# Summing the gate/up weights on VectorE alone, through three buffers

## The diff under test

VectorE sums all 128 tiles, 40, 12, 48 and 28 by stage, through three buffers instead of two; ScalarE's buffer, its loads and its 80 half sums go. In stage one VectorE takes two or three tiles in turn per layer-norm tile, in stage two one in each of the last 12 of 16 units, in stage three three per head, and in stage four 28 in a row.

```diff
--- before.py
+++ after.py
@@ -120,11 +120,9 @@
 I16 = mybir.dt.int16
 NVA = 129
 
-
-PPV = [0, 32, 40, 72, 88]
-PPA = [0, 32, 40, 72, 80]
-NPV = 2
-NSUM = PPV[-1] + PPA[-1]
+PPV = [0, 40, 52, 100, 128]
+NPV = 3
+NSUM = PPV[-1]
 
 
 def build_nc():
@@ -187,10 +185,8 @@
 
     ppes = es.enter_context(ExitStack())
     s_plv = [sem(f"s_plv{i}") for i in range(NPV)]
-    s_pla = sem("s_pla")
-    s_ppv, s_ppa = sem("s_ppv"), sem("s_ppa")
+    s_ppv = sem("s_ppv")
     pp_v = [_sb(ppes, nc, f"ppv{i}", [128, 2048]) for i in range(NPV)]
-    pp_a = _sb(ppes, nc, "ppa", [128, 2048])
 
     def pp_load_v(s, n):
         if n >= NPV:
@@ -202,21 +198,6 @@
         v.wait_ge(s_plv[n % NPV], 16 * (n // NPV + 1))
         v.reduce_sum(ppcol[:, n:n + 1], pp_v[n % NPV][:], axis=AX.X,
                      apply_absolute_value=True).then_inc(s_ppv, 1)
-
-    def pp_load_a(a, n):
-        if n:
-            a.wait_ge(s_ppa, 2 * n)
-        k = PPV[-1] + n
-        a.dma_start(out=pp_a[:], in_=dram["wgu"][128 * k:128 * (k + 1), :]).then_inc(s_pla, 16)
-
-    def pp_sum_a(a, m):
-
-        half = pp_a[:, 1024 * (m % 2):1024 * (m % 2 + 1)]
-        a.wait_ge(s_pla, 16 * (m // 2 + 1))
-        k = PPV[-1] + m
-        a.activation(half, half, AF.Abs, accum_out=ppcol[:, k:k + 1]).then_inc(s_ppa, 1)
-        if m % 2 and m + 1 < PPA[-1]:
-            pp_load_a(a, m // 2 + 1)
 
 
     s_idn, s_aux, s_iota = sem("s_idn"), sem("s_aux"), sem("s_iota")
@@ -416,8 +397,6 @@
                 a.activation(std_g[:, i:i + 1], mv_g[:, 2 * i + 1:2 * i + 2], AF.Sqrt,
                              bias=epsln[:, 0:1]).then_inc(s_std, 1)
 
-            pp_load_a(a, 0)
-            tiles = list(range(PPA[0], PPA[1]))
             a.wait_ge(s_iota, 1)
             a.activation(inv[:], iot[:], AF.Exp, scale=-LTH).then_inc(s_ca, 1)
             a.wait_ge(s_cv, 2)
@@ -445,8 +424,6 @@
                     out_kv((i - 7) // 2)
                 if i >= 14:
                     out_qc(i - 14)
-                for n in range(2):
-                    pp_sum_a(a, tiles.pop(0))
                 if i == 3:
                     a.wait_ge(s_ct, 1)
                     a.copy(sinkrep[:], pc0[:, 0:H]).then_inc(s_ca, 1)
@@ -556,7 +533,7 @@
                 if i + 1 < NVT:
                     stats(i + 1)
                 normalise(i)
-                for n in range(2):
+                for n in range(2 + i % 2):
                     pp_sum_v(v, tiles.pop(0))
                 if i == 1:
                     angle_inputs()
@@ -681,7 +658,6 @@
                 a.copy(qT3[:, 8 * hh:8 * (hh + 1), 128 * j:128 * (j + 1)],
                        heads(ptq[u % 2][:], 8)).then_inc(s_qe, 1)
 
-            tiles = list(range(PPA[1], PPA[2]))
             a.activation(k_sq[:], k_f[:], AF.Square).then_inc(s_ka, 1)
             for u in range(NU):
                 a.wait_ge(s_qm, u + 1)
@@ -703,8 +679,6 @@
                     a.wait_ge(s_kt, r + 1)
                     a.activation(k_bf[:, 512 * r:512 * (r + 1)], pkt[:], AF.Copy,
                                  scale=kqw[:, 0:1]).then_inc(s_ke, 1)
-                if u % 2:
-                    pp_sum_a(a, tiles.pop(0))
                 if u == NU - 2:
                     a.wait_ge(s_ckm, 8)
                     a.copy(ck_f[:], pck[:, 0:128]).then_inc(s_cka, 1)
@@ -783,7 +757,7 @@
                 queries(u)
                 if u == 3:
                     keys()
-                if u % 2:
+                if u >= 4:
                     pp_sum_v(v, tiles.pop(0))
             v.wait_ge(s_cka, 2)
             cp.inc(v.reduce_sum(ck_s[:, 0:1], ck_sq[:], axis=AX.X))
@@ -1026,7 +1000,6 @@
                 a.copy(wcb[4 * gr + ft][:, 256 * ch:256 * (ch + 1)], pw[:, 0:256]
                        ).then_inc(s_we, 1)
 
-            tiles = list(range(PPA[2], PPA[3]))
             for h in range(H):
                 if h >= 2:
                     a.wait_ge(s_pv, 3 * (h - 1))
@@ -1130,7 +1101,7 @@
                 evict_c(h)
                 if h:
                     evict_out(h - 1)
-                for n in range(2):
+                for n in range(3):
                     pp_sum_v(v, tiles.pop(0))
                 mask(h, 4, s_m4)
             for k in range(3):
@@ -1221,22 +1192,18 @@
 
         @block.scalar
         def _(a):
-            tiles = list(range(PPA[3], PPA[4]))
             for cc in range(16):
                 a.wait_ge(s_om, cc + 1)
                 if cc >= 2:
                     a.wait_ge(s_sat[cc % 2], 16 * (cc // 2))
                 a.copy(att_st[cc % 2][:], pa[cc % 2][:]).then_inc(s_oe, 1)
-                if tiles:
-                    pp_sum_a(a, tiles.pop(0))
-
+
         @block.vector
         def _(v):
             ch = Chain(s_sv)
             for n in range(PPV[3], PPV[4]):
                 pp_sum_v(v, n)
             v.wait_ge(s_ppv, PPV[-1])
-            v.wait_ge(s_ppa, PPA[-1])
             scale_sums(v, ch, 0, NSUM)
             scale_values(v, ch, s_st, pz, float(2 * F2 * C), 0)
             v.wait_ge(s_sv, ch.n)
```

## What the kernel has to compute

```python
xn = layernorm(x)                         # x: (4, 2048, 2048)
x = x + attention(xn) + ffn(xn)

def attention(h):                         # 16 heads of 128
    q = rmsnorm(rope(h @ Wq_c @ Wq_up))
    k, v = rmsnorm(rope(h @ Wk)), h @ Wv  # window of 512, scores capped by tanh
    ck = rmsnorm(blocks_of_16(h) @ W_comp)  # compressed keys, also the values
    ao = softmax(q @ ck) @ ck + softmax(50 * tanh(q @ k / 50)) @ v
    return (ao by groups @ Wg) @ Wo

def quant_weight(w):                      # the sums of this document feed this mean
    scale = clip(mean(abs(w)), 1e-5)
    return clip(round(w / scale), -1, 1) * scale

def bitlinear(x, w): return quant_act(x) @ quant_weight(w).T

def ffn(x):                               # w_gate_up: (16384, 2048), w_down: (2048, 8192)
    a, b = split(bitlinear(x, w_gate_up))
    return bitlinear(silu(a) * b, w_down)
```

## Baseline

| | before |
|---|---|
| time, median of 3 runs | 2507.43 us (2505.06 to 2508.14) |
| profiled execution | 2501.37 us, span 2499.8 us |
| TensorE busy | 2009.8 us (80%) |
| VectorE busy | 1453.9 us (58%) |
| ScalarE busy | 839.5 us (34%) |
| mean transfer rate | 231 GB/s |
| VectorE's sums, 88 tiles | 198.8 us |
| stage four's product on TensorE | 943.51 to 1054.18 us |

### Profiler output for the unedited kernel

One profiled execution on the slowest core, in us unless ns is written; L12 is line 12 of the kernel. 1 busy time (PEld: TensorE's weight loads), 2 busy tenths in 40 slices (PEclk: granted clock), 3 DMA queues, 4 the chain that ended last, 5 costly groups with the idle time before them and its releaser, 6 DMA issues. The chain is left out here.

```text
span 2499.8 us, 32180 instructions; the slowest of 8 cores (2474.2 to 2499.8 us)
## 1 busy us (share of the span) xinstructions
PE 2009.8 (80%) x11820; PEld 1100.2 (44%) x11820; DVE 1453.9 (58%) x1544; ACT 839.5 (34%) x1252; POOL 215.8 (9%) x336
## 2 busy tenths in 40 slices
PE   0143645587777789899999999999999677899997
PEld 0133333466666674344444444444444333344443
DVE  4687278344445342376666666666666577654452
ACT  2356435565656552123333333333111244000000
POOL 0000000000000000001110101010000122211110
PEclk9966877798999899999999999999999899899998
DMA  7999664878787857688888888888553699755451
GB/s 238 294 299 297 168 158 129 188 201 183 199 184 198 192 146 281 240 287 286 294 287 296 291 293 289 295 287 283 196 188 115 213 310 328 246 220 211 177 196 69
DMA packets 95196, 578.20 MB, mean 231 GB/s; under 512 B 11330, under 2 KB 11586, under 8 KB 38338
## 3 DMA queue, kind: packets, MB, share of 16 engines
q1 hardware_dynamic: 42514, 298.25, 34.4%
q0 software_dynamic: 45616, 231.76, 32.7%
q10 hardware_dynamic: 6912, 46.14, 5.2%
HBM read 581.35 MB, written 50.33 MB: 253 GB/s over the span
## 5 line engine op out<-in xcount | busy, mean ns | idle before, releaser
L1325 PE MATMUL pg<-k1r,wgut 128*128 128x512 bf16 x2048 | 453.3, 379 | 0.0
L1325 PE MATMUL pu<-k1r,wgut 128*128 128x512 bf16 x2048 | 452.5, 379 | 0.0
L1502 PE MATMUL pd<-k,wdt 128*128 128x512 bf16 x1536 | 337.1, 383 | 10.2 <-DVE hq L1576 6.0
L917 PE MATMUL pw<-wob,wg_b 128*128 128x256 bf16 x2048 | 259.5, 283 | 103.7 <-ACT wcb L1026 64.5
L1325 PEld LDWEIGHTS pg<-k1r,wgut 128*128 128x128 bf16 x2048 | 200.7, 98 | 241.9 <-issue 1.1
L1325 PEld LDWEIGHTS pu<-k1r,wgut 128*128 128x128 bf16 x2048 | 200.3, 98 | 241.7
L917 PEld LDWEIGHTS pw<-wob,wg_b 128*128 128x128 bf16 x2048 | 198.5, 101 | 148.1 <-issue 120.5
L1341 ACT ACTIVATE gst<-hst 128x1024 f32<-128x1024 f32 x64 | 67.6, 1056 | 575.0 <-DVE hst L1397 575.0
L203 DVE TENSOR_REDUCE ppcol<-ppv 128x1 f32<-128x2048 f32 x88 | 198.8, 2280 | 105.3 <-DMA ppv<-wgu 105.3
L1502 PEld LDWEIGHTS pd<-k,wdt 128*128 128x128 bf16 x1536 | 151.4, 99 | 195.8 <-issue 18.0
L311 PE MATMUL tp<-identb,xntm 128*128 128x128 bf16 x256 | 30.5, 307 | 187.6 <-ACT xnT L386 104.8
(11 more groups left out here) (207 smaller groups left out, 2202.6 us busy)
## 6 DMA issues: line engine op xcount, KB each, us to landing
wguf<-wgu SPq DMA_DIRECT2D x128, 1024.0 KB, 6.9
ppv<-wgu SPq DMA_DIRECT2D x88, 1024.0 KB, 9.5
wds<-wd POOLq DMA_DIRECT2D x64, 1024.0 KB, 8.6
wdf<-wd SPq DMA_DIRECT2D x64, 1024.0 KB, 8.2
ppa<-wgu ACTq DMA_DIRECT2D x40, 1024.0 KB, 11.9
wob<-wo POOLq DMA_DIRECT2D x32, 1024.0 KB, 11.9
h_spill<-hst POOLq DMA_DIRECT2D x64, 512.0 KB, 4.3
hq<-h_spill POOLq DMA_DIRECT2D x64, 512.0 KB, 6.9
```

What stands on the lines that cost most here:

```text
L917: mm = t.matmul(pw[:, 0:256], wg_b[ft][:, 128 * i:128 * (i + 1)], wo_b[un % 2][:, 256 * i:256 * (i + 1)], start=i == 0, stop=i == 15)
L1325: mm = t.matmul(heads(bank[:, 512 * th:512 * (th + 1)], 4), wgu_t[k % NWT][:, 128 * c:128 * (c + 1)], k1r4[:, 4 * th:4 * (th + 1), c, :], ...
L1502: mm = t.matmul(pd[cc % 4][:, 512 * th:512 * (th + 1)], wd_t[k % NDT][:, 128 * fl:128 * (fl + 1)], k2[f][:, 512 * th:512 * (th + 1)], star ...
```

## On the chip

The kernel now needs 1.5% less time.

The changed kernel takes 2468.64 us (2463.77 to 2469.74, 4 runs) against 2506.24 us: a ratio of 0.9847 with a 95% interval from 0.983 to 0.9864, 34 to 43 us less. The forecast had 17 us less. The profiled execution took 2463.77 us, with a span of 2462.2 us on its slowest core.

A forecast was written before the change was run, and what follows sets the result against it. It took transfers to bind stage one, VectorE stage two, TensorE-ScalarE hand-overs stage three, and tile arrival to pace stage four. The terms -18 + 9 - 19 + 11 gave -17 us: 2489 us, range 2462 to 2517.

The forecast's parts named there:

- the gain of the attention heads: Attention heads (third stage): ScalarE sheds half sums and VectorE takes a third sum per head, 19 us gained.
- the loss at the end of the sums: Fourth stage: 28 tiles at about 3.6 us each end 25 us later; less 13.9 us of wait, 11 us lost.
- I estimate 1.2 us per head: Attention heads: ScalarE sheds over 2.1 us of half sums per head, part between copies TensorE waits for; 19 us gained.
- VectorE has room for a third sum: Attention heads: VectorE can take a third tile sum per head, part of the 19 us gain.
- The layer-norm stage, forecast -18: First stage: transfers bind; 8 MB less is 29 us at 280 GB/s, 18 us kept as VectorE takes 8 sums more.
- The query stage, forecast +9: Second stage: VectorE binds, its wait for squares mostly one at the start; four more sums cost 9 us.
- Its case for a slower kernel: First and third stages gain nothing, second loses 9 us, fourth 28: 2544 us; slower by over 0.2% had chance 0.18.

## Review

### Why the prediction was wrong

It had the right sign in every stage and the right mechanism in three of the four. Its total, 17 us of gain where 38 were measured, was off because two of its four terms were mis-sized: the gain of the attention heads, by 11 us, and the loss at the end of the sums, by 6. (Its sum of -17 from the 2507.4 us of before is 2490 us, one more than it stated.)

**The main cause of the outcome.** The gain is 30.2 us in the attention heads and 20.2 us in the layer-norm stage, less 9.7 us lost in the query stage and 5.0 us before gate/up; on the mean of the cores gate/up starts 35.7 us earlier. The heads gained because ScalarE's half sums and the issues of their loads left the chain in which TensorE and ScalarE hand over one shared accumulator: with the 32 half passes alone put back, without any loads, that stage went from 457.6 to 481.2 us, and with 16 issues of 64-byte loads as well to 488.5, where it had been at 487.8 before the change. The layer-norm stage gained mostly because 8 MB less moved there: with 8 MB that nothing uses put back, in 16 loads on ScalarE's queue, it went from 269.5 to 286.4 us, and with ScalarE's passes put back only to 273.3. Both gains need the third buffer: the same kernel with two took 2549.1 us, a ratio of 1.0154 to the kernel before the change.

**The failed step: "I estimate 1.2 us per head" in the attention heads, 19 us.** The prediction took 2.1 us of half sums per head and put part of it, 1.2 us, between copies that TensorE waits for. That the whole is not paid was right; the size was not. Its 2.1 us (and its 84 us over all 80 half sums, said to be with the accumulator reads) are the passes alone; the read of 0.19 us behind each makes 2.5 us per head. In the head of the trace of before that was read, both halves stood right after an exponential and right ahead of a copy, which then began 2.00 and 2.60 us after the start of the exponential and not 0.96 us as now. Put back alone, the passes cost 1.48 us per head (23.6 over 16). The prediction also left out the waits and issues of the loads on ScalarE's own queue, 0.33 us of issue in an idle of 0.51 us per head, which its table of busy times doesn't count; put back, they cost 0.46 us per head (7.3 over 16). Together that is 1.9 us per head. The profile of before named the second term: ScalarE's copies waited 8.1 us in the heads for ScalarE's own half sums, 16 times 0.51.

The Trainium skill says in "DMA: Bandwidth & Descriptors", "Issuing engines are not separate DMA queues", that transfers run on the same 16 DMA engines whichever engine started them, so that issuing from several engines saves only the sequencer's time for the issue. The run with 64-byte loads agrees on the cost of the issue: the wait and issue on ScalarE took 7.3 us in 16 heads and brought the stage to 488.5 us, so nothing of the 487.8 before was left for the megabytes. That all queues share the same 16 engines no run here separates.

**"VectorE has room for a third sum" in the heads.** That was right for its time and wrong as a reason by itself. VectorE had the 2.28 us, but a burst of three tiles needs three tiles that have landed. With only the heads' sums moved and two buffers kept, that stage went up from 487.8 to 498.1 us and the kernel took 2518.6 us, a ratio of 1.0039 to before. There VectorE waited 5.8 us per head for tiles (86.6 over 15), and with two buffers in the full change 5.4; TensorE then waited 41.6 and 39.0 us for the masks that VectorE does after its third sum. The prediction credited the third buffer only at the end of the sums; it was worth 36.4 us in the heads.

The Trainium skill's "Trainium Kernel Development and Optimization", "Best Practices", says to double-buffer for performance. Here two buffers took 2549.1 us and three 2468.6. Two tiles in a row per head were served by two buffers before the change, where VectorE waited for none in the heads; three in a row were not.

**The layer-norm stage, forecast -18, measured -20.2.** The reason was right: bytes were most of it, at 2.1 us per MB (16.9 over 8). The size is in part luck: by its own rate of 280 GB/s the prediction had 29 us for them, and cut that to 18 without a sum. The transfers' share in the second half of the stage fell from 0.91 to 0.78, and VectorE is the busiest engine there, at 108.3 us of 130; that it now sets the pace was not tested.

**The query stage, forecast +9, measured +9.7.** The total fits by luck. The prediction had four more sums of 2.28 us, 9.1 us, on a VectorE that binds, and nothing at the stage's start. After the first query product the stage grew by 6.6 us only (by 6.2 to 6.7 in all runs with the 12 sums), so the sums found some idle time. The other 3.1 us are a longer opening, in which TensorE waits for the load of the query product's weights: 26.9 us on the slowest core before, 29.4 now. With two buffers the opening was 3.9 us shorter than with three; why that load takes longer was not tested.

**The end of the sums, forecast +11, measured +5.0.** The pace was right: 3.57 us per tile on the slowest core against 3.6 forecast. (The old pace is 4.8 us by the same reckoning and not 4.7: 38.1 us of waits over 15 tiles, plus 2.28. The prediction's 72 us use 4.8.) The term was mis-sized in both its parts, because they were read from one core. That core's VectorE had waited 13.9 us for the last product; over the eight cores the last sum had ended 16.2 us ahead of the end of that product on the mean, and it now ends 5.9 us after it. That is 22.1 us later instead of 25, against 16.2 us of slack instead of 13.9, so 5.9 us by these figures; the 0.9 us between that and the measured 5.0 stay open. The last product of that stage still takes 110.6 us.

**Its case for a slower kernel** had no gain in the layer-norm stage and the heads, a tile every 4.2 us at the end, and 2544 us. The changed kernel with two buffers came near that time, at 2549.1 us, for another reason: tiles that had not landed.

### What to carry to other kernels

When work moves off an engine that sits in a hand-over chain, count all that stood between two links there: the instruction, its accumulator read, and the wait and issue of the loads that fed it, which a table of busy times leaves out. The engine that takes the work over needs not only time but data: here a burst of three tiles through two buffers put the wait for the third straight into what stood behind the burst, and a third buffer took it away (longer bursts and more buffers were not tried). Size each stage by itself and in its parts, since a total can fit while its parts don't, and take slack over all cores and not from one.

### What the runs showed of the hardware

The issue of a load of 64 bytes on ScalarE's queue took 0.23 us and that of 1 MB 0.33 us; with the wait for the pass ahead they kept ScalarE idle for 0.40 and 0.51 us, so the small load still cost the engine that issued it more than two thirds of what the large one did. The transfers of stage four reached 328 GB/s over the stage on the slowest core with eight cores at work, at a busy share of 0.98, against 272 GB/s at 0.77 before; with two buffers they stayed at 280 GB/s and 0.82. Beside the layer norm's own loads, at most two 1 MB tiles in flight filled the transfers less than three: in the first 265 us the changed kernel moved 235 GB/s at a share of 0.74 with two buffers and 254 at 0.81 with three.
